# A hyperbolic layer's per-block work, moved from a stage of its own into the scan stage before it

## The diff under test

For chunk c of the scan, the block that was finished one chunk before gets its statistics (VectorE) and its mean subtracted (GpSimd), and one chunk later it is transposed, passed through a relu, multiplied by the weight and summed (TensorE), with squares on GpSimd and ScalarE. The relu is taken without 1/std, which is put into the short vectors later. The product goes to DRAM and is loaded again. The shared bank gets three more uses a chunk (GT_, DOT, MX); the C rows of step 12 now stand behind that step's fill matmuls; the loop over chunks is unrolled. The stage behind the scan (`hyperbolic_chain`) holds only the short vectors' chain and the sums that make x_tangent.

```diff
-        GCN, YT0, YT1, T_H, U0, U1, OUT, Z0, PROJ, DT0, DT1, C_ROWS, Z1 = range(13)
-        OF_BACK = (YT0, YT1, OUT)
+        GCN, GT_, YT0, YT1, T_H, U0, U1, OUT, Z0, PROJ, DT0, DOT, DT1, MX, C_ROWS, Z1 = range(16)
+        OF_BACK, OF_HYPER = (YT0, YT1, OUT), (GT_, DOT, MX) if fused else ()
...
+        def second(c):
+            return fused and c >= 2
...
-            with eng.Fori(0, (NB - 4) // 2) as two:
-                body(two * 2 + 1, 1, True, True, True)
-                body(two * 2 + 2, 0, True, True, True)
+            if fused:
+                for c in range(1, NB - 3):
+                    body(c, c % 2, True, True, True)
...  GpSimd
+            def centre(p):
+                at = m.x[:, p * BT:(p + 1) * BT, :]
+                mean = m.h_mv[:, p * BT:(p + 1) * BT, 0:1]
+                pool.wait_ge(h_step, 8 * p + 8)
+                if p:
+                    pool.wait_ge(misc_full, hyper_use(p - 1, GT_) + 1)
+                pool.nop(nofuse=True)
+                pool.tensor_tensor(centred, at, mean.to_broadcast([P, BT, D]), ALU.subtract).then_inc(g_centred, 1)
+            def square(p):
+                pool.wait_ge(misc_free, hyper_use(p, GT_) + 1)
+                pool.nop(nofuse=True)
+                pool.tensor_tensor(g_sq[:, :], g_t[:, :], g_t[:, :], ALU.mult).then_inc(g_squared, 1)
...
+                    if n == 7 and second(c):
+                        square(c - 2)
+                if fused and back:
+                    centre(c - 1)
                 if front:
                     step_size(c + 1, 1 - q)
...  ScalarE
+            def take_g_t(p):
+                act.wait_ge(misc_full, hyper_use(p, GT_) + 1)
+                act.activation(g_t[:, :], misc, ACT.Relu).then_inc(misc_free, 1)
+            def take_sums(p):
+                act.wait_ge(misc_full, hyper_use(p, DOT) + 1)
+                to = m.h_sums[:, p, :, :]
+                act.activation(to, misc[:, 0:2 * BT].rearrange("p (s t) -> p s t", s=2), ACT.Copy).then_inc(misc_free, 1)
+            def take_mx(p):
+                act.wait_ge(misc_full, hyper_use(p, MX) + 1)
...
+                act.activation(mx_blk, misc.rearrange("p (t d) -> p t d", d=D), ACT.Copy).then_inc(mx_ready, 1)
+                act.wait_ge(mx_ready, p + 1)
+                act.sem_inc(misc_free, 1)
+                to = m.mx_rows[p, :, :]
+                act.dma_start(to, mx_blk.rearrange("p t d -> p (t d)")).then_inc(mx_out, 16)
+            def square_mx(p):
+                for t in range(BT):
+                    to = m.mx_sq[:, p * BT + t:p * BT + t + 1]
+                    act.activation(g_t[:, t * P:(t + 1) * P], mx_blk[:, t, :], ACT.Square, accum_out=to)
...
+                    if second(c):
+                        if u == 6:
+                            take_g_t(c - 2)
+                        if u == 26:
+                            take_sums(c - 2)
+                        if u == 28:
+                            take_mx(c - 2)
+                        if u == 30:
+                            square_mx(c - 2)
                     if front:
                         front_step(c + 1, 1 - q, u)
                 if not front:
-                    silu_z(NB - 1, q)
+                    if fused:
+                        take_g_t(NB - 2)
+                        take_sums(NB - 2)
+                        take_mx(NB - 2)
+                        square_mx(NB - 2)
                     take_y_t(NB - 1, 0)
                     take_y_t(NB - 1, 1)
+                    if fused:
+                        take_g_t(NB - 1)
...
+                        act.wait_ge(mx_out, 16 * NB)
...  VectorE
+            def node_stats(p):
+                dve.wait_ge(misc_free, back_use(p, OUT) + 1)
+                for t in range(BT):
+                    at = m.x[:, p * BT + t, :]
+                    dve.bn_stats(stats[:, t, :], at).then_inc(h_step, 1)
...
+                    dve.bn_aggr(to, stats[:, t, :]).then_inc(h_step, 1)
...
                     if back and n == 9:
                         add_out(c - 1)
+                    if fused and back and n == 10:
+                        node_stats(c - 1)
...  TensorE
+            def transpose_g(p):
+                take_misc(hyper_use(p, GT_))
+                pe.wait_ge(g_centred, p + 1)
+                for t in range(BT):
+                    mm = pe.transpose(misc[:, t * P:(t + 1) * P], centred[:, t, :], m.ident[:, :])
+                mm.then_inc(misc_full, 1)
+            def sums_of_g(p):
+                take_misc(hyper_use(p, DOT))
+                pe.wait_ge(g_squared, p + 1)
+                for s, (of, by) in enumerate(((g_t, w.w_dot), (g_sq, m.ones))):
+                    for t in range(BT):
+                        mm = pe.matmul(misc[:, s * BT + t:s * BT + t + 1], of[:, t * P:(t + 1) * P], by[:, :], start=True, stop=True)
+                mm.then_inc(misc_full, 1)
+            def times_w(p):
+                take_misc(hyper_use(p, MX))
+                for t in range(BT):
+                    mm = pe.matmul(misc[:, t * P:(t + 1) * P], g_t[:, t * P:(t + 1) * P], w.w_t[:, :], start=True, stop=True)
+                mm.then_inc(misc_full, 1)
             def body(c, q, front, agg, back):
                 for n in range(ST):
                     if n in ON_DVE:
                         spread_c(c, q, n)
+                    if second(c):
+                        if n == 1:
+                            transpose_g(c - 2)
+                        if n == 11:
+                            sums_of_g(c - 2)
+                        if n == 12:
+                            times_w(c - 2)
...
-                    if n != 4 and front:
+                    if n not in (4, 12) and front:
                         front_step(c + 1, 1 - q, n)
                     if agg:
                         fill(c + 2, n)
+                    if n == 12 and front:
+                        front_step(c + 1, 1 - q, n)
+                if fused and not front:
+                    transpose_g(NB - 2)
+                    sums_of_g(NB - 2)
+                    times_w(NB - 2)
...
-    hyperbolic_in(nc, m, a, "fast")
+    hyperbolic_chain(nc, m, a)
     aggregate_compact(nc, m, out, "l2")
```

In `hyperbolic_chain` VectorE starts with the variance; its root follows on ScalarE and VectorE; the three sums are scaled by it; then come the steps of `hyperbolic_in` from norm2 on, with a shorter artanh:

```diff
+            def artanh(n, out):
+                tt(out, S("lp"), S("lm"), ALU.subtract)
+                tt(S("sq"), n, n, ALU.mult)
+                ts(S("poly"), S("sq"), 1 / 15, ALU.mult)
+                for k in (13, 11, 9, 7, 5, 3):
+                    stt(S("poly"), S("poly"), 1 / k, S("sq"), ALU.add, ALU.mult)
+                stt(S("poly"), S("poly"), 1.0, n, ALU.add, ALU.mult)
+                stt(S("poly"), out, -0.5, S("poly"), ALU.mult, ALU.add)
+                stt(S("poly"), n, 0.25, S("poly"), ALU.is_lt, ALU.mult)
+                stt(out, out, 0.5, S("poly"), ALU.mult, ALU.add)
```

More of the change, by code:

```diff
@@ L70, in __init__ @@
         self.flag = sb("flag", [1, 1], I32)
+        self.h_mv = sb("h_mv", [P, T, 2], FP32)
+        self.h_sums = sb("h_sums", [P, NB, 2, BT], FP32)
+        self.mx_sq = sb("mx_sq_sum", [P, T], FP32)
         self.acc = [ctx.enter_context(nc.psum_tensor(f"ps{k}", [P, 2, W], FP32)) for k in range(4)]
         self.adj8 = nc.dram_tensor("adj_compact", (NB, P, T * W // 2), BF16, kind="Internal").ap()
+        self.mx_rows = nc.dram_tensor("mx_rows", (NB, P, BT * D), FP32, kind="Internal").ap()
         self.b_rows = nc.dram_tensor("b_rows", (2, 2 * ST * W), FP32, kind="Internal").ap()
@@ L594, in on_vector @@
                               ALU.mult).then_inc(self.w_ready, 1)
-        dve.wait_ge(self.w_ready, 3)
+        dve.tensor_tensor(self.w_bias[:, :], self.w_bias[:, :], self.w_t[:, :], ALU.mult).then_inc(self.w_ready, 1)
+        dve.wait_ge(self.w_ready, 4)
+        dve.reduce_sum(self.w_dot[:, :], self.w_bias[:, :], axis=AX.X).then_inc(self.w_ready, 1)
+        dve.wait_ge(self.w_ready, 5)
 def mamba(nc, m, a, weights, tag, fused):
@@ L627, in mamba @@
             hs = m.agg[:, 0:LAG * 2 * BT, :].rearrange("p (r h t) d -> p r h (t d)", r=LAG, h=2)
+            centred, mx_blk = m.agg[:, T - 2 * BT:T - BT, :], m.agg[:, T - BT:T, :]
+            g_t, g_sq = sb("g_t", [P, W]), sb("g_sq", [P, W])
         else:
@@ L646, in mamba, with last_use, back_use, hyper_use @@
         block = ctx.enter_context(nc.Block())
-        GCN, YT0, YT1, T_H, U0, U1, OUT, Z0, PROJ, DT0, DT1, C_ROWS, Z1 = range(13)
-        OF_BACK = (YT0, YT1, OUT)
+        GCN, GT_, YT0, YT1, T_H, U0, U1, OUT, Z0, PROJ, DT0, DOT, DT1, MX, C_ROWS, Z1 = range(16)
+        OF_BACK, OF_HYPER = (YT0, YT1, OUT), (GT_, DOT, MX) if fused else ()
+        STEADY = [j for j in range(16) if fused or j not in (GT_, DOT, MX)]
+        FRONT = [j for j in STEADY if j not in OF_BACK + OF_HYPER]
+        SECOND = [j for j in STEADY if j not in OF_HYPER]
+        LAST = [(j, NB - 3 if j in OF_HYPER else NB - 2) for j in STEADY if j in OF_BACK + OF_HYPER]
+        LAST += [(j, NB - 2) for j in OF_HYPER] + [(j, NB - 1) for j in OF_BACK + OF_HYPER]
         def use(f, j):
```

(199 more changed lines are left out.)

19 lines of the change are left out of this document (13 added, 6 removed).

## The program it belongs to

```python
h = jnp.maximum(_layernorm(x, axis=-1), 0.0)
x = x + _L1_gnn_ref(h, adj, ...)              # graph convolution, then a Mamba scan
h = jnp.maximum(_layernorm(x, axis=-1), 0.0)  # the input of layer 2
...
# _L2_gnn_ref(h, adj, weight, bias); _norm is the 2-norm of each row
h = proj(mobius_matvec(weight, x, C_IN), C_IN)      # x @ weight.T, scaled row by row
hyp_bias = proj(expmap0(bias[None, :], C_IN), C_IN)
h = proj(mobius_add(h, hyp_bias, C_IN), C_IN)       # needs |mx|^2, |x|^2 and mx . bias of each row
x_tangent = logmap0(h, C_IN)                        # an artanh of each row's norm
support_t = adj @ x_tangent
...
```

## The kernel as it stood

| | us |
|---|---|
| median of 3 runs | 1476.26 (1475.07 to 1478.62) |
| the profiled execution's own time | 1474.3 |
| its span | 1471.3 |
| VectorE busy | 1101.9 (75%) |
| TensorE matmul busy | 1087.5 (74%) |
| ScalarE busy | 788.1 (54%) |
| GpSimd busy | 643.8 (44%) |

### One profiled run, no edit

The page is one execution under the profiler, slowest core; times in us unless marked ns, Lnnn a source line. Parts: engine busy times, 40 slices in busy tenths (PEclk is TensorE's granted clock), DMA queues, the critical chain, the costliest instruction groups (busy, mean ns, idle before and its releaser), DMA issues. The chain is left out here.

```text
span 1471.3 us, 22322 instructions
## 1 busy us (share of the span) xinstructions
PE 1087.5 (74%) x6904; PEld 715.0 (49%) x6904; DVE 1101.9 (75%) x1522; ACT 788.1 (54%) x1310; POOL 643.8 (44%) x378
## 2 busy tenths in 40 slices
PE   0366686667766588999999999999876340299995
PEld 0133443343333235555565565656555240288884
DVE  5788899888887508999899898998999455522223
ACT  3755545555554446676766766767764352133333
POOL 4011111111111019889898898988986141200000
PEclk9998989998989799999999999999976665699998
DMA  8388898888884324534425334242130000255551
GB/s 260 142 318 321 322 348 312 324 319 309 319 321 153 125 103 148 169 112 146 150 75 188 128 118 155 89 164 85 69 116 29 4 0 0 90 154 171 164 160 48
DMA packets 63301, 247.45 MB, mean 168 GB/s; under 512 B 8072, under 2 KB 8720, under 8 KB 50256
## 3 DMA queue, kind: packets, MB, share of 16 engines
q1 hardware_dynamic: 47392, 217.87, 43.9%
q10 hardware_dynamic: 15840, 28.84, 5.1%
HBM read 217.19 MB, written 29.49 MB: 168 GB/s over the span
## 5 line engine op out<-in xcount | busy, mean ns | idle before, releaser
L1019 DVE TENSOR_TENSOR_SCAN agg<-ps,state_fast,bx_fast 128x512 f32<-128x512 f32 x320 | 390.0, 1267 | 71.4 <-POOL bx_fast L800 36.6
L800 POOL TENSOR_TENSOR bx_fast<-dtu_fast,bbc_fast 128x1024 f32<-128x1024 f32 x160 | 373.5, 2363 | 18.9 <-DVE agg L1019 15.9
L976 ACT ACTIVATE ps<-dts_fast,decay_fast 128x512 f32<-128x512 f32 x320 | 216.0, 686 | 121.6 <-DVE agg L1019 109.4
L257 ACT ACTIVATE sign_out<-adj 128x2048 bf16<-128x2048 uint32 x100 | 191.0, 1910 | 150.5 <-DVE bits L281 150.3
L290 DVE TENSOR_TENSOR masked<-bits,ps 128x1024 bf16<-128x1024 fp8e4 x200 | 235.6, 1218 | 24.1 <-DVE bits L281 20.8
L328 PE MATMUL ps<-h_halves,masked 128*128 128x257 f16 x1600 | 231.9, 292 | 11.0 <-DVE masked L290 10.2
L454 PE MATMUL ps<-h_halves,bits_l 128*128 128x257 f16 x1600 | 177.9, 274 | 69.7 <-DMA bits_l<-adj_compact 69.7
L1181 PE MATMUL ps<-bits_fast,h_halves 128*128 128x512 fp8e4 x800 | 194.7, 386 | 24.1 <-DVE h_halves L159 24.1
L316 PE MATMUL ps<-y_block,yt 16*128 16x512 bf16 x400 | 82.4, 416 | 164.6 <-DVE masked L290 90.5
L454 PEld LDWEIGHTS ps<-h_halves,bits_l 128*128 128x128 fp8e4 x1600 | 156.4, 98 | 91.1 <-issue 69.9
L328 PEld LDWEIGHTS ps<-h_halves,masked 128*128 128x128 bf16 x1600 | 148.2, 103 | 86.8 <-issue 42.7
(11 more groups left out here) (262 smaller groups left out, 1216.8 us busy)
## 6 DMA issues: line engine op xcount, KB each, us to landing
adj<-in_adj SPq DMA_DIRECT2D x100, 1024.0 KB, 5.8
bbc_fast<-b_rows SPq DMA_DIRECT2D x80, 512.0 KB, 4.1
adj_compact<-bits ACTq DMA_DIRECT2D x100, 256.0 KB, 5.3
bits_fast<-adj_compact SPq DMA_DIRECT2D x40, 640.0 KB, 4.7
bits_l<-adj_compact SPq DMA_DIRECT2D x40, 640.0 KB, 4.0
cbc_fast<-b_rows SPq DMA_DIRECT2D x40, 256.0 KB, 4.2
x_cur<-in_x SPq DMA_DIRECT2D x1, 2560.0 KB, 9.2
h_block<-in_L_gnn_h SPq DMA_DIRECT2D x10, 256.0 KB, 5.5
```

The source lines that it names most:

```text
L257: act.activation(junk[:, k % 2, :], adj[:, k % RING, :].bitcast(U32), ACT.Sign, accum_out=m.nz[:, bass.ds(ib * NCH + k, 1)]).then_inc(coun ...
L800: pool.tensor_tensor(bx[:, n % LAG, :, :], dtu[:, :, :], bbc[:, n // 2 % 4, n % 2, :].unsqueeze(1).to_broadcast([P, 2, W]), ALU.mult).then ...
L976: act.activation(da[u % 3], dts[:, q, h, :], ACT.Exp, scale=decay[:, h * ST + n:h * ST + n + 1]).then_inc(a_ready, 1)
L1019: dve.tensor_tensor_scan(hs[:, n % LAG, h, :], da[u % 3], bx[:, n % LAG, h, :], state[:, u:u + 1], ALU.mult, ALU.add).then_inc(scan_done, 1)
```

## Forecast, written ahead of the run

Where work goes away, the prediction took a serial stage behind the scan to bound the kernel. Its sum was 1476 - 43 + 28 = 1461 us, between 1440 and 1482, faster with 0.77.

## Measured

Change in run time: -1.4%.

The changed kernel takes 1456.49 us (median of 4 runs, 1455.45 to 1458.18) against 1477.44 us before; the ratio is 0.986, 95% interval 0.984 to 0.988, so it is about 21 us faster. Its profiled span is 1453.4 us, 17.9 us under the span before.

The account below looks back on a forecast made before the run.

Parts of the forecast that it names:

- 43 us off: From the scan's last addition to x to the coefficients: moving work out of the serial stage brings the end about 43 us earlier.
- 28 back: Inside the scan: 3.5 us a chunk over seven chunks and 4 us for the others, 28 us given back.
- the wait behind block 8: Behind the last chunk: block 8's turn stands in front of the last add on TensorE, about 6 us.
- block 9's turn: Behind the scan: block 9 runs through VectorE, GpSimd, TensorE and ScalarE alone, then its store lands, about 13 us.
- 34 us for the chain: Stage behind the scan: the short-vector chain's 32.4 us, about 4 us taken off and about 6 us put back.
- the variance, its root and a ScalarE table load: Chain behind the scan: these, with the table load hidden before, put about 6 us back.
- the 4 us counted for the shorter artanh: Chain behind the scan: two shorter artanh and some fused steps take about 4 us off.
- The steady chunks, 3.5 us each: Scan chunks: 3.5 us more each over seven chunks; VectorE gets 1.24 us more, TensorE about 3.5 us.
- The named mechanism of the steady chunks: Scan chunks: sums ahead of the second step-size product start it about 2 us later; its softplus holds a decay a scan awaits.
- The prediction's other worry, the C rows' own later place: Scan chunks: the C rows move behind 12 fill matmuls, where ScalarE waits for them in front of a decay; no separate size.
- The strongest way to the other side, 6 to 7 us a chunk by the shared bank's turns: Scan: each shared PSUM bank turn delays decays in full, scan stage grows 47 us, time 1480 us; slower overall given 0.16.

## Review

### Why the prediction was right, and which of its terms were not

**The main cause, as predicted.** A stage that ran alone behind the scan, 96.75 us from the last add to x to the coefficients, became one of 45.7 us; 51.1 us came off the path that sets the end, and 30.5 us were given back inside the scan stage, which had little room on TensorE. The trace's sum is 30.5 - 51.1 = -20.6 us in the stages concerned, the measured medians differ by 20.9 us (1477.44 to 1456.49). Not all of that is the move's: unrolling the loop over chunks, which came with the change, was by itself worth 6.4 us in the kernel before.

The prediction said 43 us off and 28 back, 15 in all. It counted the wait behind block 8 at the end of the scan with the 43; in its terms 40.0 us came off (51.1 less the 11.1 by which the last period grew) and 19.4 us were given back in the chunks (30.5 less the same 11.1). So the end was put about 3 us too good and the chunks about 9 us too dear; the two partly cancel, and the sum is nearer than its larger term by luck. At the end the chain took 3.5 us less than predicted, block 8's wait 5.1 us more and block 9's turn 2.2 us more. In the chunks 5.3 us are the unrolled loop, which had no term: the eight periods ahead of the last add up to 472.4 us before, 467.1 unrolled and 491.8 changed, so against the unrolled kernel 24.8 us were given back.

**The stage behind, 34 us for the chain: it took 30.5 us.** The prediction put about 6 us back for the variance, its root and a ScalarE table load; from the variance to the end of norm2 (the first step of the old chain, L1768 here) it took 5.0 us (1196.46 to 1201.50), 2.4 of them a wait for a bias load; the table load that was counted did not come. The rest from there to the coefficients fell from 32.1 us to 25.4 us, by more than the 4 us counted for the shorter artanh. The difference is two table loads of 1.28 us that the kernel before had on this path and the changed one has not, because a set with both Ln and Exp, which the kernel loads by name in the scan (1129.17 us), is still in place. ScalarE in the kernel before:

```profile
1213.37 1.28 ACT L1369 ACT_TABLE_LOAD   x1
1214.66 0.27 ACT L1369 ACTIVATE l_y_fast<-l_lnv_fast 128x81 f32<-128x81 f32 x1
...
1216.90 1.28 ACT L1371 ACT_TABLE_LOAD   x1 [1.96 <-DVE l_norm_fast L1442]
1218.19 0.24 ACT L1371 ACTIVATE l_lp_fast<-l_norm_fast 128x40 f32<-128x40 f32 x1
```

and ScalarE at the same steps of the changed kernel:

```profile
1201.60 0.27 ACT L1711 ACTIVATE hc_lnv<-hc_norm 128x81 f32<-128x81 f32 x1 [4.42 <-DVE hc_norm L1768]
1201.90 0.27 ACT L1712 ACTIVATE hc_y<-hc_lnv 128x81 f32<-128x81 f32 x1
...
1204.16 0.24 ACT L1714 ACTIVATE hc_lp<-hc_norm 128x40 f32<-128x40 f32 x1 [1.98 <-DVE hc_norm L1774]
```

The Trainium skill, page "ScalarE activation tables: per-element evaluation and per-set limits", section "What a function is on this engine", says that two functions in one set need no switch; the trace agrees: Ln, Exp and Ln again follow with no load, up to the Tanh. Behind the Tanh each of the three has a load of 1.28 us in front of it again (1216.52, 1218.07 and 1221.34 us), as in the kernel before.

**The end of the scan, about 6 us for block 8's turn: the stretch between the last two adds to x grew by 11.1 us** (30.11 to 41.21 us). This term and block 9's are where the prediction put too little. The mechanism was right and the size was off. Block 8's transposes, sums and product stand in TensorE's order ahead of the scan's last add. Each link waits for another engine, from the transposes at 1162.7 us to the delayed add at 1170.6 us. With block 8's turn left out that stretch was 32.66 instead of 41.21 us and the kernel took 1449.4 us: 8.6 us of the 11.1 are that turn. The eight sum matmuls took 3.4 us there (1.53 and 1.84 us for the two halves), where the granted clock was 0.56, against 2.1 us in the steady chunks at 1.00. Block 9's turn, put at 13 us, took 15.2.

**The steady chunks, 3.5 us each: they cost 2.75 us, and the loop gave some back.** A chunk's period is taken from one add to x to the next; the 60.1 us that the prediction started from is one of those with the loop's turn in it. Unrolling, which the prediction left out of its sum, is a gain of its own: the kernel before, unrolled and nothing else, took 1471.48 us (ratio 0.9963, interval 0.9945 to 0.9981), and its periods were 58.7 us where they had been 59.0 and 60.1 to 60.5 in turn. How much of that survives beside the moved work wasn't measured apart. The Trainium skill, page "Runtime: NRT & Kernel Launch", section "Instruction fetch mechanics", says that a taken branch to a page of instructions that isn't at hand has to wait for it; the periods agree with a cost at every second chunk, but no run here shows the fetch itself. Against those 58.7 us the changed chunk's 61.43 us are 2.75 us more.

**The named mechanism of the steady chunks fell.** The prediction held that the sums delay the second step-size product by standing ahead of it, and that the softplus and a decay then hold a scan. With that product put ahead of two adds (1.94 us) the kernel took 1462.5 us, no less than the changed one; the decay's wait of 1.18 us went, and the period stayed at 61.30 us in the steady chunks where the clock was 1.00: the C rows that TensorE spreads later in its order came later by as much. (The prediction's other worry, the C rows' own later place, was tried by no run.) Three more kernels say what it is instead. Without seven of eight sum matmuls the kernel took 1446.3 us; the period fell by 1.51 us and TensorE's busy time by 1.49 us. With three quarters of the statistics left out, 0.7 us on VectorE, it fell by 0.11 us; with both left out by 0.18 us beyond the sums alone. In all of these the period is TensorE's busy time plus 2.45 to 2.54 us (58.89 of 61.43 in the changed kernel, then 57.40 of 59.91, 58.78 of 61.32 and 57.22 of 59.74 us, and 58.85 of 61.30 us with the product moved); it was 3.05 us in the unrolled kernel of before, with 55.65 us of work. One period in the run with the product moved says it without an edit: at a granted clock of 0.95 TensorE's busy time was 62.11 us and the period 64.60, both 3.3 us longer than at 1.00, with the other engines' busy times unchanged. So TensorE's in-order stream sets the steady period, and it is the amount of work on it that counts, not the place, as far as one reordering can tell. Since a busy TensorE in the records is not one at its peak, that constancy is read with the runs and not alone.

**The strongest way to the other side, 6 to 7 us a chunk by the shared bank's turns, didn't come in the steady chunks.** Three more turns of the bank were in each of them, which cost 2.75 us in all. Only the last period ahead of the end grew like that, from 57.16 us (55.69 in the kernel before, unrolled) to 63.21. Its chunks have no aggregation left to fill in, TensorE is busy for 42.2 of the 63.2 us, and so its amount of work doesn't explain it. The trace there:

```profile
1086.64 1.47 PE L1353 MATMUL ps<-l_w_dot_fast,g_t_fast 128*128 128x1 f32 x8 [2.13 <-ACT dts_fast L957]
...
1095.06 1.22 DVE L1126 TENSOR_TENSOR ps_fast<-agg,ps 128x1024 f32<-128x1024 f32 x1 [3.13 <-PE ps L1257]
```

The sums wait 2.13 us until ScalarE has read the step size out of the bank, then they and what follows run at a granted clock of 0.64 (1086.6 to 1096.0 us), and VectorE waits 3.13 us for a spread of the C rows that stands behind them; in the unrolled kernel the clock was 1.00 at that place and VectorE did not wait for a spread in the whole period. So in this one period a turn of the bank does show as a wait ahead of the scans. With one sum matmul of eight the period was 61.37 us, with thin statistics as well 59.45; the bank's turns alone were not taken out, and what each of them and the clock cost there stays open.

### What to carry to other kernels

Work moved from a serial stage into a busy one is paid for at the price of the engine that is nearest to full there, here TensorE at 96% of the steady period, so count the added busy time of that engine and not the chain of waits that it passes through. That holds only while the engine is full: in the one period where TensorE had slack, the moved work cost not 2.75 but 7.5 us against the unrolled kernel, through waits and a lower granted clock. Look separately at the last round, too: what stands in an engine's order ahead of the last add is in series with the end, and its links cost more than in the steady rounds. When a change also unrolls a loop or leaves out table loads, count those as terms of their own; here the one is worth up to 6 us and the other 2.6 us.

### What the runs showed of the hardware that was not expected

- One turn of the loop over two chunks showed as 1.4 to 1.8 us in the period that has it (60.09 to 60.49 us, against 58.7 us unrolled).
- A matmul with one column isn't cheap: eight of fp32, 128x1 each, 16 records with as many weight loads, took 2.1 us at a granted clock of 1.00 (1.05 and 1.03 us for the two halves) and 3.7 us behind the scan at 0.50 (1.84 and 1.85 us).
- The same instructions with one product moved ahead of two adds gave a granted clock of 0.97, 0.95 and 0.89 in three periods, where the changed kernel had 1.00, 1.00 and 0.95, and periods of up to 64.95 us.
